# Attention in a vision tower: the division by the softmax sums moves from VectorE to GpSimd, and the static plan gets other priorities

## What was changed

The multiplication by the reciprocals is executed by GpSimd (`divide`, task "ratio"). `normalize_chunk` on VectorE is cut into `flip` (transpose and reciprocal) and `unflip` (transpose back), two tasks that the plan places apart from each other. The `order` numbers change: query products of a pair ("turn") come closer together, splits further apart, maxima and the shift made from them earlier, values later, clears earlier. Nothing else that is computed changes.

```diff
+def chunk_width(c):
+    return -(-(Q_CHUNKS[c][1] - Q_CHUNKS[c][0]) // 32) * 32
...
         for c in range(9):
-            order = 2 * q - 2.9 + c / 9
+            order = 2 * q - 2.9 + c * 0.04
...
-            task("pool", ("split", q, step), 2.3, 2 * q - 1.9 + step / 10,
+            task("pool", ("split", q, step), 2.3, 2 * q - 1.9 + step * 0.19,
...
-        task("sp", ("load_z", m, 0), 0.6, m - 1.0, earlier("residual", m, 2, 2), ("store_z", m // 2, 0), lands=5.0)
+        task("sp", ("load_z", m, 0), 0.6, m - 1.4, earlier("residual", m, 2, 2), ("store_z", m // 2, 0), lands=5.0)
...
-            order = m - 1.3 + 0.9 * q / N_MAX
+            order = m - 2.05 + 0.9 * q / N_MAX
...
-        task("pool", ("split_shift", m, 0), 1.2, m - 3.0, ("shift", m, 0), earlier("shift_rows", m, 1))
-        task("pe", ("shift_rows", m, 0), 0.15, m - 0.9, ("split_shift", m, 0))
-        task("act", ("take_row", m, 0), 0.25, m - 0.9, ("shift_rows", m, 0), earlier("place", m, 1))
+        task("pool", ("split_shift", m, 0), 1.2, m - 3.8, ("shift", m, 0), earlier("shift_rows", m, 1))
+        task("pe", ("shift_rows", m, 0), 0.15, m - 1.5, ("split_shift", m, 0))
+        task("act", ("take_row", m, 0), 0.25, m - 1.5, ("shift_rows", m, 0), earlier("place", m, 1))
...
-                    task("pool", ("clear", m, x), 0.5, m + x / (2 * N_SETS) - 0.5, ("exp", m, x))
+                    task("pool", ("clear", m, x), 0.5, m + x / (2 * N_SETS) - 1.3, ("exp", m, x))
...
-            task("pe", ("values", m, g), cost, m + (sets[-1] + 2.5) / N_SETS, ("exp", m, 2 * sets[-1] + 1),
+            task("pe", ("values", m, g), cost, m + (sets[-1] + 4.6) / N_SETS, ("exp", m, 2 * sets[-1] + 1),
...
-                 back("norm", m, c, 3, 1))
-            task("dve", ("norm", m, c), 0.4 + w * 0.0042, at, ("gather", m, c), back("output", m, c, 3, 1))
-            task("pe", ("output", m, c), 0.05 + w * 0.00175, at, ("norm", m, c), back("output", m, c, 3, 1))
+                 back("flip", m, c, 3, 1))
+            task("dve", ("flip", m, c), 0.3 + w * 0.0015, at - 0.9, ("gather", m, c), back("unflip", m, c, 3, 1))
+            task("pool", ("ratio", m, c), 0.1 + w * 0.0023, at - 0.5, ("flip", m, c))
+            task("dve", ("unflip", m, c), 0.05 + w * 0.0015, at - 0.1, ("ratio", m, c), back("output", m, c, 3, 1))
+            task("pe", ("output", m, c), 0.05 + w * 0.00175, at, ("unflip", m, c), back("output", m, c, 3, 1))
...
+            def divide(m, c):
+                n, w = 3 * m + c, chunk_width(c)
+                cells = by_query[:, 0:w].rearrange("p (b r) -> p b r", r=32)
+                ratio = den_recip[:, 0:w // 32].unsqueeze(2).to_broadcast([P, w // 32, 32])
+                pool.wait_ge(inverted, START + n + 1)
+                pool.tensor_tensor(cells, cells, ratio, ALU.mult).then_inc(scaled, 1)
...
-            def normalize_chunk(m, c):
-
-                n, w = 3 * m + c, -(-(Q_CHUNKS[c][1] - Q_CHUNKS[c][0]) // 32) * 32
-                cells = by_query[:, 0:w].rearrange("p (b r) -> p b r", r=32)
-                ratio = den_recip[:, 0:w // 32]
+            def flip(m, c):
+
+                n, w = 3 * m + c, chunk_width(c)
                 dve.wait_ge(unnormed_ready, START + n + 1)
                 dve.transpose(by_query[:, 0:w], unnormed[:, 0:w]).then_inc(turned, 1)
                 dve.wait_ge(turned, START + n + 1)
-                dve.reciprocal(ratio, by_query[:, HD:w:32]).then_inc(inverted, 1)
-                dve.wait_ge(inverted, START + n + 1)
-                dve.tensor_tensor(cells, cells, ratio.unsqueeze(2).to_broadcast([P, w // 32, 32]), ALU.mult)\
-                   .then_inc(scaled, 1)
+                dve.reciprocal(den_recip[:, 0:w // 32], by_query[:, HD:w:32]).then_inc(inverted, 1)
+
+            def unflip(m, c):
+
+                n, w = 3 * m + c, chunk_width(c)
                 dve.wait_ge(scaled, START + n + 1)
```

More of the change, by code:

```diff
@@ L1105, in _ @@
                     split_shift(m)
+                elif kind == "ratio":
+                    divide(m, x)
                 elif kind == "add":
@@ L1368, in _ @@
                     take_shift(m)
-                elif kind == "norm":
-                    normalize_chunk(m, x)
+                elif kind == "flip":
+                    flip(m, x)
+                elif kind == "unflip":
+                    unflip(m, x)
                 elif kind == "residual":
```

## What the kernel has to compute

```python
h = _rmsnorm(x, ln1_w)
q = (h @ wq.T).reshape(Bx, Tx, NH, HD).transpose(0, 2, 1, 3)
k = (h @ wk.T).reshape(Bx, Tx, NKV, HD).transpose(0, 2, 1, 3)
v = (h @ wv.T).reshape(Bx, Tx, NKV, HD).transpose(0, 2, 1, 3)
q = q * cos + _rotate_half(q) * sin
k = k * cos + _rotate_half(k) * sin
k = jnp.repeat(k, NREP, axis=1)
v = jnp.repeat(v, NREP, axis=1)
scores = jnp.einsum('bhtd,bhsd->bhts', q, k) / jnp.sqrt(jnp.float32(HD))
scores = jnp.where(causal[None, None], scores, jnp.float32(-1e+30))
att = jax.nn.softmax(scores, axis=-1)
y = jnp.einsum('bhts,bhsd->bhtd', att, v).transpose(0, 2, 1, 3).reshape(Bx, Tx, Cx)
x = x + y @ wo.T
```

## The kernel as it stood

| | |
|---|---|
| time, median of 3 runs | 3291.74 us (3290.32 to 3297.04) |
| profiled execution, its own time | 3295.1 us |
| profiled execution, span | 3293.4 us |
| mean granted TensorE clock | 0.922 |
| TensorE (PE) busy over the span | 2950.6 us, 90% |
| VectorE (DVE) busy | 2382.4 us, 72% |
| ScalarE (ACT) busy | 1797.2 us, 55% |
| GpSimd (POOL) busy | 988.3 us, 30% |

### One profiled run, no edit

How to read it: one execution, slowest core, us unless ns; L and a number is a source line. 1 busy time by engine, 2 the same in 40 slices (tenths; PEclk the granted TensorE clock), 3 DMA queues, 4 the chain that set the end, 5 groups by cost and what they waited for, 6 DMA issues and landing times. The chain is left out here.

```text
span 3293.4 us, 48285 instructions
## 1 busy us (share of the span) xinstructions
PE 2950.6 (90%) x16735; PEld 1258.8 (38%) x16735; DVE 2382.4 (72%) x4419; ACT 1797.2 (55%) x2758; POOL 988.3 (30%) x1115
## 2 busy tenths in 40 slices
PE   6884479999999999999999869999999999999998
PEld 2331134444444444444444323333333333333333
DVE  3896368788788888888887446666777767666666
ACT  4661125566556665555655545555555555555555
POOL 0000344544454444545541212222222222222221
PEclk8997569889898988899989979999999999999999
DMA  3212253234433343333333010000000000000000
GB/s 124 88 69 70 72 108 62 65 79 84 84 69 74 79 83 78 75 74 73 74 59 49 12 35 26 26 26 26 26 26 26 26 26 26 26 26 26 26 26 14
DMA packets 76640, 176.76 MB, mean 54 GB/s; under 512 B 22736, under 2 KB 22736, under 8 KB 76272
## 3 DMA queue, kind: packets, MB, share of 16 engines
q1 hardware_dynamic: 75824, 171.19, 22.2%
q10 hardware_dynamic: 576, 2.49, 0.3%
HBM read 93.50 MB, written 71.21 MB: 50 GB/s over the span
## 5 line engine op out<-in xcount | busy, mean ns | idle before, releaser
L1165 ACT ACTIVATE a_probs<-psum 128x516 f32<-128x516 f32 (+5 forms) x1152 | 656.7, 598 | 471.3 <-PE psum L1470 459.5
L1771 ACT ACTIVATE e_gate<-psum,unscale 128x512 f32<-128x512 f32 (+2 forms) x712 | 483.9, 685 | 543.3 <-PE psum L2013 533.4
L2013 PE MATMUL psum<-e_halves,w 128*128 128x512 f16 (+2 forms) x2846 | 724.0, 380 | 29.3 <-ACT e_gate L1771 29.3
L1906 DVE SCALAR_TENSOR_TENSOR e_hidden<-psum,unscale,e_gate 128x512 f32<-128x512 f32 (+2 forms) x711 | 531.4, 747 | 255.1 <-PE psum L2013 167.2
L1453 PE MATMUL psum<-a_split 96*128 96x512 bf16 (+3 forms) x1536 | 522.0, 365 | 55.2 <-DVE a_maxima L1323 42.3
L1323 DVE TENSOR_REDUCE a_maxima<-psum 128x1 f32<-128x512 f32 (+2 forms) x704 | 462.7, 684 | 145.7 <-PE psum L1453 71.3
L1470 PE MATMUL psum<-a_split 99*128 99x258 bf16 (+5 forms) x2304 | 467.0, 288 | 32.4 <-ACT a_probs L1165 24.4
L2013 PEld LDWEIGHTS psum<-e_halves,w 128*128 128x128 f16 (+2 forms) x2846 | 286.7, 107 | 498.3 <-issue 149.5
L1058 POOL TENSOR_SCALAR_AFFINE_SELECT a_probs<-a_probs 128x256 f32<-128x256 f32 x512 | 204.1, 412 | 564.6 <-ACT a_probs L1165 561.4
L1320 DVE CUSTOM_DVE_ANT_0 a_allowed<-psum,a_causal 128x384 f32<-128x384 f32 (+1 forms) x512 | 301.5, 617 | 47.8 <-PE psum L1453 44.2
L1491 PE MATMUL psum<-a_probs,a_values 128*32 128x258 f32 (+4 forms) x4608 | 335.4, 405 | 0.0
(11 more groups left out here) (238 smaller groups left out, 3607.8 us busy)
## 6 DMA issues: line engine op xcount, KB each, us to landing
a_split<-scratch_parts SPq DMA_DIRECT2D x192, 128.2 KB, 4.6
scratch_parts<-a_parts SPq DMA_DIRECT2D x16, 769.5 KB, 3.9
a_split<-scratch_parts SPq DMA_DIRECT2D x192, 64.1 KB, 4.8
e_x<-scratch_x SPq DMA_DIRECT2D x17, 513.0 KB, 4.4
e_h<-scratch_h SPq DMA_DIRECT2D x17, 513.0 KB, 5.2
scratch_h<-h SPq DMA_DIRECT2D x16, 513.0 KB, 4.6
scratch_mixed<-o SPq DMA_DIRECT2D x16, 513.0 KB, 4.6
a_pair_h<-scratch_h SPq DMA_DIRECT2D x16, 513.0 KB, 3.7
```

Source lines behind the costliest of these rows:

```text
L1165: act.activation(pr[(2 * at + half) % RING][0:keys, :, 0:n], psum[0:keys, b:b + 2, 0:n], ACT.Exp, scale=HD ** -0.5).then_inc(exps, 1)
L1771: act.activation(gate[y % GATE_RING][0:held, :], bank[A_BANKS[y % 2]][0:held, :], ACT.Silu, scale=chip.unscale[0:held, 0:1]).then_inc(gate ...
L1906: dve.scalar_tensor_tensor(hidden[i][0:held, :], bank[B_BANKS[y % 2]][0:held, :], chip.unscale[0:held, 1:2], gate[y % GATE_RING][0:held, : ...
L2013: ins = pe.matmul(to[0:held, :], weights[:, at:at + held], cut(halves[slot][b], c), start=part == 0, stop=part == 1)
```

## Measured

New time over old: 0.9764, so faster.

The kernel after takes 3214.82 us (median of 4 runs, 3204.64 to 3220.1) against 3291.03 us before on the same chip (4 runs, 3286.06 to 3297.04): a ratio of 0.9764, with a 95% interval of 0.9734 to 0.9793, or 76 us less. The forecast was 3255 us, about half of that gain; its range began at 3205 us.

What follows compares the result with a forecast made beforehand. TensorE, busy 188.65 of 200 us in the attention, and its waits with VectorE were taken to bound the kernel. About 1.2 us an image back, net of new waits, gives 37 us: 3255 us, range 3205 to 3293.

Steps and rivals of the forecast that it cites:

- the waits between TensorE and VectorE are on the path: Attention: scores for the maxima need a PSUM bank VectorE has emptied; that wait ends most of TensorE's idle time there.
- the stretched multiplications: VectorE's multiplication in the attention: 0.56 us with GpSimd idle, 2.36 us beside a GpSimd split step; 3.0 us an image.
- GpSimd's multiplication, put at 0.9 us: Attention: GpSimd takes about 0.9 us for a chunk, 2.4 us an image, for which it has room.
- 1.2 us of idle time an image: Expected gain from TensorE's idle time in the attention, less new waits between VectorE and GpSimd: 37 us.
- the removed stalls: TensorE standing 1.54 us for want of a maximum soon after a 2.36 us multiplication; their removal gives most of the gain.
- the granted clock of 0.91: TensorE's granted clock in the attention, 0.91, should stay unchanged.
- the bound of the sum: TensorE's attention idle time, 2.6 us an image, bounds the gain at about 82 us for 32 images, unless busy time shrinks.
- The strongest way to the slow side: Attention: divisions queue behind GpSimd's 2.36 us splits, VectorE stands at unflip, TensorE waits 0.6 us an image more: 3311 us.

## Looking back

### Why the prediction was too low by half

**The main cause of the measured 76 us is the other order of the work; the other engine is the smaller part.** With the normalisation cut into two tasks of VectorE's plan (with their own order numbers and modelled costs), and nothing else, the kernel took 3245.69 us, 43.4 us less than before. With the multiplication moved to GpSimd in the old order, and nothing else, it took 3277.03 us, 12.0 us less. Both together took 3213.25 us, 74.8 us less, which is the whole result. So 43 us are the order's, and the engine gives another 31 us once the order lets VectorE do something else while GpSimd multiplies: in the old order VectorE waited for GpSimd for 97.4 us between its transposes, in the kernel after for 30.0 us. The order numbers of the diff, which favour maxima and a pair's queries, give nothing on top (0.9773 without them, 0.9764 with them, and the intervals overlap), though on the old kernel alone they gave 48.5 us. Most of what the two changes of the order win is thus the same loss.

**Right: the waits between TensorE and VectorE are on the path, and the stretched multiplications are real.** The forecast read from the trace that a multiplication takes 0.56 us on VectorE alone and 2.36 us beside a long GpSimd operation. Of the 96 in the trace of before, 27 took over 0.9 us, 1.92 us in the mean; the other 69 took 0.53 us in the mean. With the multiplication left out, the kernel in its old order took 23 us less, all of it idle time of TensorE. The Trainium skill, page "SBUF — State Buffer", section "Who interferes with whom", says that a VectorE instruction with two SBUF inputs contends with a GpSimd instruction that reads SBUF; the trace agrees, with 2.36 against 0.56 us, and VectorE's operations with one SBUF input, such as the transposes (at most 0.58 us over 96 of them), never stretch. GpSimd's multiplication, put at 0.9 us, took 0.83 us.

**Right in size, and only in part by the source named: TensorE's idle time.** The forecast took back 1.2 us of idle time an image, 37 us in all, "mostly by the removed stalls", which are the stretched multiplications. Idle time did fall by 35.3 us. The multiplication has a share in it: leaving it out altogether in the old order lowers idle time from 97.2 to 65.7 us, and moving it to GpSimd in the old order to 78.3 us. But the other order alone, with the multiplication still on VectorE, lowers it as well, to 73.5 us, and there only 3 of the 96 multiplications are stretched. GpSimd's multiplication still gained 31 us in that order, so it is not the stretch alone that costs. It also frees VectorE's queue (busy for 1023.3 us instead of 1082.0 between these two kernels); that this room is what counts is argued and not shown. That 37 meets 35.3 so closely is partly luck.

**Wrong: the granted clock of 0.91 was to stay, and TensorE's busy time with it.** This is the step that failed, and with it the bound of the sum. The forecast limited the gain to idle time "unless TensorE's busy time shrinks as well", and then gave that no weight. Busy time shrank by 43.7 us for the same matmuls, more than half of the gain. So the bound of 82 us is not what limited the gain, though the measured 76 us lie under it. (It was read from 200 us; over the whole attention TensorE's idle time was 97.2 us.) The clock was low for 246 us before and for 157 us after, 89 us less. A matmul for the maxima shows 0.39 us at the upper level (2.4 GHz) and 0.61 us at the lower (1.2 GHz), and where the next one follows at once it starts 0.22 us later at the upper level and 0.40 us later at the lower (timeline below, 1212.30 and 1208.25 us). From these rows an estimate: between 36% and 45% of each us at the lower level is lost, thus 32 to 40 us of the 43.7. In before, after and the six variants of this study the busy time goes with the clock: 1317 to 1326 us at 0.91, 1299 at 0.92, 1290 at 0.93, 1274 at 0.94 and 0.95. No run changed the clock and nothing else, so that the clock causes the shorter busy time is a reading, if a close one. In the whole time it may be worth less: of nine executions of one and the same kernel before, one showed a mean clock of 0.927 and took 3278.9 us, the others 0.922 to 0.924 and 3285.2 to 3290.0 us, which is about 9 us for some 26 us less at the lower level.

Busy time follows the order more than the engine. Leaving the multiplication out, or moving it to GpSimd, in the old order left busy time and clock as they were, and moving it back to VectorE in the kernel after left them too (1273.9 us). Only in the order with the cut and the old order numbers did the engine matter: 1289.5 us with the multiplication on VectorE, 1273.9 us with it on GpSimd.

What the order changes can be seen around two falls of the clock, cut into stretches of about 3.4 us (from and to, length, then busy us and instructions of TensorE, its weight loads, VectorE, ScalarE and GpSimd, granted clock, DMA share, GB/s). First the kernel before:

```profile
1198.50:1201.90 3.40, 3.40 (x33) 2.54 (x25) 3.27 (x9) 1.06 (x4) 0.00 (x0) 1.00 0.87 152
1201.90:1205.30 3.40, 3.35 (x9) 0.83 (x7) 2.39 (x8) 3.37 (x4) 0.41 (x1) 0.50 1.08 136
1205.30:1208.70 3.40, 2.68 (x12) 1.09 (x12) 2.77 (x6) 3.37 (x4) 0.41 (x1) 0.50 1.04 200
1208.70:1212.10 3.40, 3.15 (x14) 1.50 (x15) 2.81 (x5) 2.31 (x5) 2.96 (x3) 0.50 0.06 16
1212.10:1215.60 3.50, 3.50 (x19) 1.26 (x20) 2.37 (x4) 1.97 (x4) 2.21 (x4) 0.51 0.37 150
1215.60:1219.00 3.40, 3.40 (x35) 1.51 (x28) 1.79 (x3) 2.31 (x4) 1.06 (x1) 1.00 0.40 105
```

Then the kernel after:

```profile
1204.70:1208.10 3.40, 3.18 (x38) 2.35 (x30) 2.84 (x8) 1.47 (x3) 3.37 (x5) 1.00 1.08 124
1208.10:1211.50 3.40, 3.40 (x23) 1.03 (x22) 1.17 (x2) 0.83 (x3) 3.40 (x4) 0.50 1.09 124
1211.50:1214.90 3.40, 3.40 (x17) 1.55 (x16) 3.06 (x8) 1.53 (x3) 1.68 (x2) 0.99 0.30 54
```

And TensorE's timeline of the kernel after in this place:

```profile
1205.85 0.39 PE L1469 MATMUL psum<-a_split 96*128 96x512 bf16 x1
1206.17 2.14 PE L1437 MATMUL psum<-late,a_pair_hn 64*128 64x32 f32 x18
1208.25 0.61 PE L1469 MATMUL psum<-a_split 96*128 96x512 bf16 x1
1208.65 0.42 PE L1486 MATMUL psum<-a_split 99*128 99x128 bf16 x2
1209.00 2.36 PE L1507 MATMUL psum<-a_probs,a_values 128*32 128x384 f32 x16
...
1212.30 0.39 PE L1469 MATMUL psum<-a_split 96*128 96x512 bf16 x1
1212.52 0.28 PE L1486 MATMUL psum<-a_split 99*128 99x128 bf16 x2
```

In both kernels the clock falls just after the value projection of an image (18 matmuls of 32 columns; in the kernel before they run from 1198.81 for 2.12 us). In the kernel after 16 matmuls with the values follow, and the clock is back in the next stretch. In the kernel before ScalarE is taken up with the normalisation of the next pair (3.37 of 3.40 us busy), so no exponentials come from 1202.5 to 1207.3 us and no value products until 1215 us; TensorE has the output product, scores and maxima, 9 to 19 matmuls in a stretch, and the clock stays low for 13.7 us. Neither the busy share nor the number of matmuls tells the level: the stretch with 9 matmuls reads 3.35 of 3.40 us busy, and one with 17 matmuls has 0.99 where one with 19 has 0.51.

This is one place and not a rule. Read in steps of 0.5 us, the attention of the kernel before has 32 stretches of low clock and that of the kernel after 26; 18 and 21 of them begin within 7 us after a value projection. The 89 us lie in the long ones: those of 10 us or more add up to 160 us (12 of them) before and to 71 us (5) after, the short ones to 86 and 84 us. But in the kernel after, too, the clock stays low for 17 us after the value projection that ends at 992.2 us, though value products start at 995.86 us; there as well ScalarE is busy 3.37 of 3.40 us. DMA is at its fullest around these falls (a share of 1.04 to 1.14). Which of these brings the clock down is open, since no run moved the projection, ScalarE's work or the DMA alone; what is shown is that the other order shortens the time at the lower level.

**The strongest way to the slow side did not come.** The forecast feared that VectorE would stand at unflip behind GpSimd's splits, for 3311 us. VectorE's waits there were 18.5 us in 800 us of the kernel after. With the normalisation kept in one piece, and the multiplication on GpSimd, they were 97.4 us over the attention, and most of the engine's gain is gone (12.0 us instead of 31): there the fear comes closest to the truth, and even so the kernel was faster than before.

### What to carry to other kernels

When a static in-order plan holds a chain of dependent instructions as one task, cut it at its waits first: here that alone gave 43 us (the order numbers and modelled costs of the new tasks included), and moving one link to a less busy engine gave 12 us without the cut and 31 us with it. A bound on the gain from a busy engine's idle time is no bound as long as the granted clock is below 1: read the granted clock stretch by stretch in both kernels, and add up the time at the lower level, since the busy share does not show it. Of two halves of a change, test each alone: here the moved and cut division and the new order numbers each did much alone (75 and 48 us), and the order numbers were superfluous.

### What the runs showed of the hardware that was not expected

- The clock fell to its lower level in the kernel before right after a stretch that the profile shows as 3.40 of 3.40 us busy, which holds 18 small matmuls (64x32, 2.12 us together). The Trainium skill, page "TensorE: Matmul & The Clock Gate", section "What's actually happening", says that a hardware monitor sets the clock by how busy the array has recently been. The rows agree only if one does not take the profile's busy share for that: the mean granted clock moved between 0.91 and 0.95 over eight kernels whose TensorE was 93.1% to 95.8% busy, and it was highest (0.95) with 81.8 us of idle time and low (0.92) with the least, 57.3 us.
- GpSimd's multiplication took 0.82 to 0.83 us for 384 columns and 0.66 to 0.67 us for 288, over all 96, beside VectorE's work; the one on VectorE took 0.457 to 2.378 us. The slower engine was the steadier one.
- The stretch depends on which of the two starts first. In the kernel whose only change was the order, 13 multiplications on VectorE started some 0.06 us ahead of a GpSimd operation of 64x1026 and took their usual 0.56 us; the GpSimd operation then took 2.72 us, where it took 2.36 us in the kernel before. With GpSimd 0.42 us ahead, VectorE's multiplication was the one that stretched, to 2.36 us.
